# Weighted sums of two chunks in one go, at every second step, with the denominators' totals behind them

### What does this kernel compute?

```python
x = L0_attn_x                                    # 1 x 2048 x 512, float32
# attention: 16 query heads of 32, one key and value head for all of them, no mask
qkv = layernorm(x) @ w_attn.T                    # 512 for q, 32 for k, 32 for v
q, k = rotary(q), rotary(k)
attn = softmax(q @ k.T * 32 ** -0.5)             # 16 heads x 2048 x 2048
y = (attn @ v, heads side by side) @ w_out.T
x = x + layernorm(y)
# linear layer
z = layernorm(x) @ (weight * scale_weight[:, None]).T + bias
out = x + layernorm(z)
```

### What does the change do?

The strings of the steps are rewritten. The weighted sums of two chunks stand side by side in every second step (those of chunks c-4 and c-3 at step c), and four of the six totals stand right behind such a pair. The units and the other totals are spread over other places as well: steps 0, 14 and 15 have no unit, and step 5 has three instead of two. The loop on TensorE counts which chunk's sum is next. No other engine's program is edited, except that VectorE's reductions follow the units' new distribution over the steps.

```diff
-STEPS = ("wsstss", "uusswsusu", "swsusus", "wssuustsu",
-         "suswss", "uusstssw", "sswss", "uusswss",
-         "uusswsus", "uswsusus", "wsususs", "ustsususw",
-         "sususwus", "sususwsu", "sustssw", "sstssw")
+STEPS = ("sswwtss", "usususus", "uswwsuss", "ustsusus",
+         "suswwss", "ussusus", "suswwtsus", "usususs",
+         "suswwsus", "usususs", "suswwtsus", "usususs",
+         "suswwtsus", "ususss", "sswwtss", "ssss")
...
+                        pv = c - PV_LAG
                         for what in step:
                             if what == "s":
                                 scores(g * KC + c, b, c, h)
                                 h += 1
-                            elif what == "w" and c >= PV_LAG:
-                                weighted_sum(g, c - PV_LAG)
-                            elif what == "w" and before:
-                                weighted_sum(g - 1, KC + c - PV_LAG)
+                            elif what == "w":
+                                if pv >= 0:
+                                    weighted_sum(g, pv)
+                                elif before:
+                                    weighted_sum(g - 1, KC + pv)
+                                pv += 1
```

More of the change, by code:

```diff
@@ L53 @@
 assert SUM_ENDS[-1] == KC - 1 and SUMS % 2 == 0
-STEPS = ("wsstss", "uusswsusu", "swsusus", "wssuustsu",
-         "suswss", "uusstssw", "sswss", "uusswss",
-         "uusswsus", "uswsusus", "wsususs", "ustsususw",
-         "sususwus", "sususwsu", "sustssw", "sstssw")
+STEPS = ("sswwtss", "usususus", "uswwsuss", "ustsusus",
+         "suswwss", "ussusus", "suswwtsus", "usususs",
+         "suswwsus", "usususs", "suswwtsus", "usususs",
+         "suswwtsus", "ususss", "sswwtss", "ssss")
 UNITS = [step.count("u") for step in STEPS]
 LATE_TOTALS = sum(step.count("t") for step in STEPS[:PV_LAG])
-assert len(STEPS) == KC and sum(UNITS) == MAXUNITS and all(s.count("s") == HG and s.count("w") == 1 for s in STEPS)
+assert len(STEPS) == KC and sum(UNITS) == MAXUNITS and all(s.count("s") == HG for s in STEPS)
+assert all(s.count("w") == 2 * (c % 2 == 0) for c, s in enumerate(STEPS))
 assert sum(step.count("t") for step in STEPS) == SUMS
```

### Where does the old version spend its time?

How to read it: one execution, slowest core, us unless ns; L and a number is a source line. 1 busy time by engine, 2 the same in 40 slices (tenths; PEclk the granted TensorE clock), 3 DMA queues, 4 the chain that set the end, 5 groups by cost and what they waited for, 6 DMA issues and landing times.

```text
span 1258.8 us, 18485 instructions
## 1 busy us (share of the span) xinstructions
PE 1150.9 (91%) x5856; PEld 575.7 (46%) x5856; DVE 930.8 (74%) x1002; ACT 710.8 (56%) x1273; POOL 791.5 (63%) x231
## 2 busy tenths in 40 slices
PE   6988989898989999998989898989898989888996
PEld 6973534344443434343434343434343434334884
DVE  6988667778786868686868686868686868546776
ACT  5530656555656565565556565656565656574564
POOL 2360667677776767676768676867676858652443
PEclk9985899999999999999999999999999999999999
DMA  4310000010101010101010101010101010005541
GB/s 140 107 52 5 21 7 20 1 26 1 26 1 26 0 26 0 26 0 26 0 26 0 26 0 27 0 26 0 27 0 26 0 26 1 1 1 170 169 147 50
DMA packets 35981, 38.89 MB, mean 31 GB/s; under 512 B 4560, under 2 KB 21584, under 8 KB 35920
## 3 DMA queue, kind: packets, MB, share of 16 engines
q1 hardware_dynamic: 35920, 38.23, 10.5%
HBM read 12.78 MB, written 4.19 MB: 13 GB/s over the span
## 4 chain that ended last, share of the span: by engine, by line
PE 67%; DVE 17%; issue 10%; POOL 2%; ACT 1%; DMA 1%; SPq 0%; DVEq 0%; POOLq 0%; ACTq 0%
PE s_ps L865 19%; PE mx_ps L809 16%; PE o_ps L874 16%; PE mx_ps L791 8%; DVE max_part L632 7%; PE den_ps L885 6%; DVE neg_parts L690 5%; DVE rden L698 4%; PE s_ps L781 1%; PE mx_ps L865 1%; POOL o_t L460 1%; PE o_ps L781 1%; DVE o_sb L703 1%; DMA x_in<-x 0%; PE mx_ps L854 0%
## 5 line engine op out<-in xcount | busy, mean ns | idle before, releaser
L632 DVE TENSOR_REDUCE max_part<-mx_ps 128x1 f32<-128x1024 f32 x502 | 588.3, 1218 | 244.4 <-PE mx_ps L809 244.3
L567 ACT ACTIVATE probs<-s_ps 128x512 f32<-128x512 f32 x960 | 544.1, 597 | 348.1 <-PE s_ps L865 323.0
L299 POOL TENSOR_TENSOR chunk_sum<-probs 128x2048 f32<-128x2048 f32 x93 | 425.0, 4570 | 325.4 <-ACT probs L567 229.7
L865 PE MATMUL s_ps<-q_op,k_op 98*128 98x512 f32 x980 | 402.4, 454 | 3.9 <-DMA q_op<-neg_t 2.9
L809 PE MATMUL mx_ps<-k_op,q_op 96*128 96x512 f32 x1004 | 326.3, 418 | 19.8 <-DVE max_part L632 18.9
L865 PEld LDWEIGHTS s_ps<-q_op,k_op 98*128 98x128 f32 x980 | 179.5, 196 | 306.9 <-ACT probs L567 245.6
L304 POOL TENSOR_TENSOR chunk_sum<-chunk_sum,probs 128x2048 f32<-128x2048 f32 x62 | 287.4, 4636 | 9.0 <-POOL chunk_sum L299 5.9
L874 PE MATMUL o_ps<-probs,v_sb 128*32 128x512 f32 x2048 | 283.7, 634 | 1.2 <-ACT o_sb L533 1.2
L809 PEld LDWEIGHTS mx_ps<-k_op,q_op 96*128 96x128 f32 x1004 | 188.9, 196 | 94.1 <-DVE max_part L632 59.5
L885 PE MATMUL den_ps<-chunk_sum,ones 128*32 128x512 f32 x768 | 112.7, 662 | 2.4 <-POOL chunk_sum L304 2.4
L874 PEld LDWEIGHTS o_ps<-probs,v_sb 128*32 128x32 f32 x2048 | 43.4, 111 | 107.0 <-issue 73.6
(11 more groups left out here) (79 smaller groups left out, 817.5 us busy)
## 6 DMA issues: line engine op xcount, KB each, us to landing
q_op<-q_hi SPq DMA_DIRECT2D x128, 64.0 KB, 2.0
x_in<-x SPq DMA_DIRECT2D x16, 256.0 KB, 2.7
q_op<-q_lo SPq DMA_DIRECT2D x64, 64.0 KB, 2.0
att_t<-q_hi SPq DMA_DIRECT2D x16, 256.0 KB, 3.2
att_t<-q_lo SPq DMA_DIRECT2D x16, 256.0 KB, 3.3
xe_in<-x SPq DMA_DIRECT2D x16, 256.0 KB, 2.7
out<-o_t SPq DMA_DIRECT2D x16, 256.0 KB, 2.2
wqkv<-w_qkv_t SPq DMA_DIRECT2D x4, 288.0 KB, 4.5
```

What stands on the lines that cost most here:

```text
L299: first = on.tensor_tensor(at, probs[:, ring[0], :], probs[:, ring[1], :], ALU.add)
L567: nc.scalar.activation(probs[:, i % PRING, h * QB:(h + 1) * QB], s_ps[:, h % 2, :], ACT.Exp, scale=SCALE).then_inc(exp_done, 1)
L632: nc.vector.tensor_reduce(max_part[:, h * UT + u, keys:keys + 1], unit_room(g, k), AX.X, ALU.max).then_inc(mx_reduced, 1)
L865: nc.tensor.matmul(dst, k_op[:, c * P:(c + 1) * P], q_op[:, b, h, :], start=True, stop=True).then_inc(qk_done, 1)
```

### What were the times without the change?

| | |
|---|---|
| time, median of 3 runs | 1261.24 us (1259.95 to 1262.4) |
| span of the profiled execution | 1258.8 us |
| TensorE busy (matmul) | 1150.9 us, 91% |
| VectorE busy | 930.8 us, 74% |
| GpSimd busy | 791.5 us, 63% |
| ScalarE busy | 710.8 us, 56% |
| shares of the chain that ended last | TensorE 67%, VectorE 17%, issue 10% |
| VectorE reductions of maximum units (L632) | 502, mean 1218 ns |
| TensorE weighted sums (L874) / totals (L885) | 283.7 us / 112.7 us busy |

### Did it help?

Change in run time: +11.6%.

The changed kernel takes 1409.55 us (median of four runs) against 1261.82 us for the kernel before in the same comparison: 1.1164 times as long, 95% interval 1.1134 to 1.1194, or 147.7 us more. That is far above the predicted 1280 us and outside its range.

What follows compares the result with a forecast made beforehand. TensorE was taken to bound the kernel. Per block, -4.5 + 3.7 + 4.4 - 1 gave +2.6 us, VectorE's account +1.3; over 15 blocks 20 to 39 us, the last block keeping its 4.5 us gain: 1280 us, range 1245 to 1312.

Steps and rivals of the forecast that it cites:

- fewer runs of sums and totals: In each block: isolated runs of weighted sums fall from 22 to 9, 0.35 us each, about 4.5 us gained.
- wait of a unit behind reciprocal and product: In step 5: the third unit waits for product and one reduction, about 5 us of idle TensorE instead of 1.3.
- more waiting in the first step and in pairs of steps: First step's four units, and five units per pair of steps behind long sums: about 1.4 and 3 us more waiting.
- turn to the next block: At the block's end: only four scores cover ScalarE's copy and the maxima's transfer, about 4 us lost instead of 5.
- VectorE's account: VectorE's reductions and gaps, first to last unit of a block: from 50.4 us to about 52, giving +1.3 us a block.

### Why was the prediction wrong?

The direction was right and the size was not: 18 us were forecast and 148 came.

**The cause.** The new order puts matmuls of one kind in rows: sums in pairs, and between the pairs units and scores with nothing else among them. TensorE makes a unit in 0.47 us and a score in 0.23, VectorE reduces a unit in 1.13 and ScalarE takes a score in 0.54, and each has two buffers. In a row of units or scores TensorE therefore falls to the pace of the other engine, and in a long run of sums the other engine runs dry. TensorE's idle time rose from 4.6 to 11.0 us a block, and its mean granted clock fell from 0.95 to 0.90. By itself the clock holds up a block by at most some 7.5 us instead of 3.2 (estimate: the missing share of the clock times the block's 75.4 and 64.8 us; some of it falls into idle time). Blocks of the changed kernel, all with 11.0 us of idle time, took 73.2 us at a clock of 0.93 and up to 80.5 at 0.85.

Leaving out half of VectorE's reductions, reciprocal and product took 204 us off the new order and 136 off the old one, so the gap shrank from 148 to 79 us. With the exponentials halved as well, in the new order alone, 47 us more went; 32 us over the old order with VectorE's half were left.

**The steps that failed.** The forecast added up four gains and losses of a block. Beside them stands what one block of each kernel shows, from its first unit to the first of the next (386.04 to 449.53 before, 421.56 to 494.69 after). The figures after are estimates: what a stretch took, less what its matmuls take elsewhere at full clock.

| us a block | forecast | shown |
|---|---|---|
| fewer runs of sums and totals | -4.5 | -4.2 |
| wait of a unit behind reciprocal and product | +3.7 | +3.8 |
| low clock behind that wait | nothing | +3.0 |
| more waiting in the first step and in pairs of steps | +4.4 | +4.8 |
| scores at ScalarE's pace | nothing | about +4 |
| turn to the next block | -1 | -2.3 |
| sum | +2.6 | about +9 (measured: +9.6) |

The two terms put at nothing are the steps that failed: together some 7 us a block, where the whole forecast was 2.6. The means of ten blocks lie 10.6 us apart, as the clock falls further in other blocks.

- **The runs of sums (forecast: 4.5 us a block gained): borne out by the trace, as an estimate.** A pair in the new order holds TensorE 1.85 us and a single sum 1.00 with 0.2 us at its edges, 0.35 us saved. The forecast counted 22 runs before; there are 21, since the sums of a block's last step and of the next one's first stand together already (and five of the six totals, not four, stand behind a pair now). The Trainium skill, page "TensorEngine Tiling (Array Packing)", section "Key Properties", says that changing the tiling mode drains TensorE; the 0.1 us on either side of a run, which sums with 32 columns have and scores with 128 do not, agree.
- **The wait behind reciprocal and product (forecast: about 5 us): right, with its consequence left out of the sum.** The third unit of step 5 waited 5.08 us, of which some 3.3 are the product's meeting with a GpSimd addition, unknown to the forecast. The forecast charged the idle time alone, though at the turn it had charged a low clock. Behind the wait the granted clock was 0.58 over 5.79 us, close to the lower of its levels (1.2 of 2.4 GHz), which added about 2.3 us (5.8 us from that unit to the total of the next step, against 3.5 for the same work at full clock), and 3.0 in the block ahead of it. A unit moved into the same place of the old order cost 100 us with a wait of 5.74 us a block. The Trainium skill, page "TensorE: Matmul & The Clock Gate", section "What's actually happening", says that the clock is passed at half or full rate by how busy TensorE has been recently; the trace agrees.
- **ScalarE's pace: not in the forecast at all, though it let runs of scores grow.** The timeline of TensorE after shows five scores in a row between the last unit and the pair of step 14 (at 483.78):

```profile
481.08 0.62 PE L866 MATMUL s_ps<-q_op,k_op 98*128 98x512 f32 x2
482.16 0.98 PE L866 MATMUL s_ps<-q_op,k_op 98*128 98x512 f32 x2 [0.46 <-ACT probs L568]
483.35 0.50 PE L866 MATMUL s_ps<-q_op,k_op 98*128 98x512 f32 x1 [0.21 <-ACT probs L568]
```

  They took 2.7 us, where 0.23 each and an edge of 0.1 give 1.3; at the seam of two steps three took 1.4 instead of 0.7. Added up over that block it is some 4.6 us, of which the old order had about 0.5 (an estimate, as waits for one engine hide those for another). Much of it lies between matmuls that the trace counts as busy, so the waits named for it add up to 38.9 us only.
- **VectorE's account (forecast: 52 us from the first unit to the last reduction): far too short.** It measured 60.5 us in one block of the changed kernel (422.21 to 482.71), against the 50.4 that the forecast gave for the kernel before. (52 would be 1.6 us more; its sum took 1.3.) In the trace a long run of sums finds one unit ready: TensorE, slowed by the reductions, delivers the last unit just ahead of the run, the one before it is already taken, and VectorE then stands idle for 1.71 us in a pair and 2.6 in a pair with a total. VectorE's gaps between first and last unit add up to 15.3 us in that block.
- **The turn (forecast: about 4 us lost instead of 5): better than forecast, for another reason.** About 2.7 us were lost: four scores and the transposition took 3.7 us (487.06 to 490.77) where 1.0 would do. The 3.27 us ahead of the transposition went because the conversion of the maxima took 0.18 us instead of 3.95, having come clear of GpSimd's addition, and with it the low clock behind. More work ahead of the transposition, which the forecast counted on, was not needed for that: with VectorE's work halved in the old order, where the transposition keeps its place, the conversion took 0.18 us too and the wait fell from 52.1 us in all to 1.7.
- **The pairs as such: no gain where they were tried alone.** With the sums paired and the units left in their old steps the kernel took 1287.98 us, 2% more than before; with the new places and single sums it took 1349.53. In the old order ScalarE caught up during the single sums: pairing alone raised the waits named for it from 0.7 to 23.2 us.

What stays open is the share of the clock in each of these numbers, since no run held the clock fixed, and the last 32 us: the chain of copy and transfer at the turn is seen in them, but no run took it away. Nor was the old order run with both VectorE's work and the exponentials halved; TensorE's idle time of 0.1 us a block with VectorE's half alone leaves it little to gain. How much of the loss hangs on where GpSimd's additions meet VectorE's short operations was not tried either: halving VectorE's work also moved these meetings.

### What carries over to other kernels?

In an order written by hand for an engine that feeds two others through two buffers each, an item that saves a restart may also be the pause in which the consumers catch up: before grouping items, lay the consumer's time for each row of its own kind beside the producer's. Charge a wait of TensorE with the slow stretch behind it, not with its idle time alone, and look at the busy time for a hidden part. When a long consumer operation sits in a fixed place, count how many items the producer issues until it ends: here one unit in the wrong place cost 100 us.

### What did the runs show of the hardware?

- The clock fell without any long wait: in the new order with the third unit of step 5 moved behind the next pair of sums, waits of 0.16 to 0.40 us in a row were followed by matmuls at half speed from 523.16 on (granted clock 0.50 up to 530.0), and the mean clock was 0.91. In the old order with VectorE's work halved, where TensorE's idle time was 0.1 us a block, it was 1.00.
- Short VectorE operations on SBUF ended with GpSimd's addition, or up to 0.6 us behind it, when they met one. The subtraction of 128x512 took 0.68 us alone and 4.82 beside an addition that ran from 545.88 to 550.44, in the new order with ScalarE's exponentials halved. The conversion of 128x16 maxima took 3.95 us in the kernel before and 0.18 in the changed one. The Trainium skill, page "SBUF — State Buffer", section "SBUF: two separate sides", says that VectorE and GpSimd share a pair of ports as an exclusive lock, for VectorE operations with two inputs in SBUF among others; the trace of the subtraction agrees. In that kernel two such meetings fall into a block, and it took 62 us more than with the full exponentials.
